# A one-core attention kernel: the first weights moved behind the first x on SP's queue, all engine orders redrawn, statistics in four sets

## The chip, the core and the metric

The kernel runs on one core of a Trainium2 chip. The metric is the device time of one execution in microseconds, as the median of several runs. The core has a matrix engine (TensorE, PE in the profile; PEld is its weight load), a vector engine (VectorE, DVE), an activation engine (ScalarE, ACT), a general engine (GpSimd, POOL) and a queue engine that only issues transfers (SyncE, SP).

## What is computed

Eight batches of a 16 x 16 x 128 image go through two attention layers. Cut to what matters, with x of one batch as 256 tokens by 128 channels:

```python
h = group_norm(x, groups=32) * gn_scale + gn_bias       # statistics over 256 tokens x 4 channels
q, k, v = h @ wq + bq, h @ wk + bk, h @ wv + bv
x1 = x + softmax(q @ k.T * 128**-0.5) @ v @ wo + bo      # first layer
q, k, v = split(x1 @ w_qkv + b_qkv)                      # second layer, 8 heads of 16
ctx = softmax(k, over tokens).T @ v                      # per head
y = softmax(q, over 16 channels) @ ctx @ w_out + b_out
out = x1 + y * sigmoid(gamma) + beta
```

## The kernel before, in words

Everything is kept transposed: channels lie on the 128 partitions, the 256 tokens of a batch on the free axis. The first layer's weights are folded: `a_product` makes A = wq wk^T, `wvo_product` makes wv wo, so that per batch the first layer is u = A h (`u_product`), scores = u^T h (`s_product`), values (`val_product`), transposes of the probabilities (`p_transposes`) and `att_product`. Batch 0 runs in plain float32; the others split each float32 operand into a rounded high part and a rest (`h_high`, `h_low`, `u_high`, `u_low`, later `x1T_high`, `x1T_low`) and multiply in three passes (`split_product`, lines 989 to 992).

Per batch the work goes round all engines. DVE takes the channel statistics when x has landed (`channel_stats`, line 591) and spreads them (`spread_stats`); PE sums them over the channels of a group (`gather`); DVE aggregates (`group_stats`) and adds epsilon (`add_eps`); POOL raises to the power -0.5 (`set_rstd`, line 260); DVE normalises (`h_norm`, line 618). The batches are grouped for this in the sets of `STAT_SETS`: five before. After the scores, DVE takes the row maxima (`s_max`, line 629), ACT the exponentials (`s_exp`), DVE the reciprocal of their sum (`s_recip`), POOL or DVE scales the probabilities (`normal_probs`, line 273 on POOL), PE transposes them, ACT copies them back (`pT_copy`), PE multiplies with the values, and DVE adds x (`x1_sum`). The second layer follows in the same manner, for pairs of batches up to batch 5 and singly for 6 and 7, with `q_product`, `kT_product`, `v_product`, `ctx_product`, `m_product` and `y_product` on PE and `y_sum` and the store at the end.

Nothing schedules this at run time: the order on each engine is written out by hand, one list per engine, with semaphore waits between the steps. So an engine that waits holds up all that stands behind it in its own list. The PSUM banks that each product uses are in tables by batch (`U_PS`, `S_PS`, ...). SP's list issues x of the eight batches, then `w_vo` and `w_one`, then waits for each output and stores it. The first weights, `qk_s` (with the bias and scale vectors), are issued by ACT at its start (line 433). `turn_over` on PE is a matmul of zeros that only fills time.

Of the kernel before, what the change touches and what calls it, by code (L numbers as in the profile page):

```python
# [5 lines left out]
F32 = mybir.dt.float32  # L6
F32R = mybir.dt.float32r
ALU = mybir.AluOpType
# [13 lines left out]
def build(nc, xT, w_qk, w_vo, w_one, yT):  # L22
# [9 lines left out]
    STAT_SETS = [(0, 1), (1, 2), (2, 4), (4, 6), (6, 8)]  # L32
# [3 lines left out]
    with ExitStack() as ctx:  # L36
# [12 lines left out]
        neg_half = sb("neg_half", [P, J])  # L49
# [23 lines left out]
        rstd = sb("rstd", [P, B])  # L73
# [28 lines left out]
        A_PS = 2  # L102
        AB_PS = 4
        WVO_PS = 2
        VB_PS = 0
        YB_PS = 0
        GR_PS = 1
        GATHER_PS = [0, 3, 5, 7, 1]
        U_PS = [6, 1, 7, 4, 6, 3, 7, 1]
        S_PS = [3, 7, 2, 0, 4, 6, 2, 1]  # L110
        VAL_PS = [6, 6, 5, 4, 2, 5, 2, 7]
        ATT_PS = [1, 2, 3, 3, 4, 3, 2, 6]
        KT_PS = [0, 0, 7, 0, 4, 0, 2, 1]
        QT_PS = [5, 0, 4, 0, 6, 0, 0, 6]
        V_PS = [5, 0, 0, 0, 3, 0, 7, 0]
        KTR_PS = [6, 0, 5, 0, 5, 0, 7, 5]
        CTX_PS = [3, 1, 4, 0, 6, 1, 5, 4]
        M_PS = [3, 1, 5, 2, 3, 4, 7, 1]
        Y_PS = [7, 3, 4, 3, 6, 0, 5, 2]
        REST_PS = 5  # L120
# [37 lines left out]
        half_ready, eps_ready, ident_ready, groups_ready, heads_ready, sig_plus = (sem(n) for n in ("half_ready", "eps_ready", "ident_ready", "groups_ready", "heads_ready", "sig_plus"))  # L158
        rstd_ready, a_lo_ready, w1_lo_ready, h_lo_ready_pool, pn_ready_pool, qsh_ready = (sem(n) for n in ("rstd_ready", "a_lo_ready", "w1_lo_ready", "h_lo_ready_pool", "pn_ready_pool", "qsh_ready"))
        x1T_lo_ready_pool, x1b_ready_pool, q_ready_pool, sig_exp, a_ready, a_hi_ready = (sem(n) for n in ("x1T_lo_ready_pool", "x1b_ready_pool", "q_ready_pool", "sig_exp", "a_ready", "a_hi_ready"))  # L160
        u_ready, wvo_plain_ready, w1_hi_ready, wvo_ready, h_hi_ready_act, probs_ready = (sem(n) for n in ("u_ready", "wvo_plain_ready", "w1_hi_ready", "wvo_ready", "h_hi_ready_act", "probs_ready"))
        u_hi_ready, val_ready_act, pT_ready, x1T_hi_ready_act, qb_ready_act, kexp_ready = (sem(n) for n in ("u_hi_ready", "val_ready_act", "pT_ready", "x1T_hi_ready_act", "qb_ready_act", "kexp_ready"))
        v_ready, k_ready, qexp_ready, m_ready, place_ready, stats_ready = (sem(n) for n in ("v_ready", "k_ready", "qexp_ready", "m_ready", "place_ready", "stats_ready"))
        bq_ready, spread_ready, sig_ready, mv_ready, a_scaled_ready, h_ready = (sem(n) for n in ("bq_ready", "spread_ready", "sig_ready", "mv_ready", "a_scaled_ready", "h_ready"))
        a_bias_ready, veps_ready, smax_ready, h_lo_ready_dve, val_ready_dve, s_inv_ready = (sem(n) for n in ("a_bias_ready", "veps_ready", "smax_ready", "h_lo_ready_dve", "val_ready_dve", "s_inv_ready"))
        u_lo_ready, h_hi_ready_dve, v_bias_ready, x1T_ready, x1T_lo_ready_dve, pn_ready_dve = (sem(n) for n in ("u_lo_ready", "h_hi_ready_dve", "v_bias_ready", "x1T_ready", "x1T_lo_ready_dve", "pn_ready_dve"))
        x1T_hi_ready_dve, qb_ready_dve, qt_ready, qmax_ready, kmax_ready, kinv_ready = (sem(n) for n in ("x1T_hi_ready_dve", "qb_ready_dve", "qt_ready", "qmax_ready", "kmax_ready", "kinv_ready"))
        y_bias0_ready, y_bias_ready, ctx_ready, x1b_ready_dve, qsum_ready, qinv_ready = (sem(n) for n in ("y_bias0_ready", "y_bias_ready", "ctx_ready", "x1b_ready_dve", "qsum_ready", "qinv_ready"))
        qT_ready, y_ready, q_ready_dve, eps_done, gr_done, a_done = (sem(n) for n in ("qT_ready", "y_ready", "q_ready_dve", "eps_done", "gr_done", "a_done"))
        gather_done, a_bias_done, u_done, wvo_done, s_done, v_bias_done = (sem(n) for n in ("gather_done", "a_bias_done", "u_done", "wvo_done", "s_done", "v_bias_done"))  # L170
        val_done, pT_done, att_done, qT_done, kT_done, v_done = (sem(n) for n in ("val_done", "pT_done", "att_done", "qT_done", "kT_done", "v_done"))
        ktr_done, y_bias_done, ctx_done, m_done, y_done = (sem(n) for n in ("ktr_done", "y_bias_done", "ctx_done", "m_done", "y_done"))
# [4 lines left out]
        @block.sync  # L177
        def _(sp):
            def load_x(b):
                sp.dma_start(xT_all[:, b, :], xT[b]).then_inc(x_in[b], 16)  # L180

            def load_vo():
                sp.dma_start(vo_s[:, :], w_vo).then_inc(vo_in, 16)

            def load_one():
                sp.dma_start(one_s[:, :], w_one).then_inc(one_in, 16)

            def store(b):
# [24 lines left out]
            sp.wait_ge(y_ready, 7)
            store(6)
            sp.wait_ge(y_ready, 8)
            store(7)
            sp.wait_ge(stored, 16 * B)

        @block.gpsimd
        def _(pool):  # L220
# [78 lines left out]
            pool.wait_ge(mv_ready, 2)  # L299
# [25 lines left out]
            pool.wait_ge(h_hi_ready_dve, 2)  # L325
            h_low(6)
            pool.wait_ge(s_inv_ready, 5)
            normal_probs(4)
            pool.wait_ge(s_inv_ready, 6)
            normal_probs(5)  # L330
            pool.wait_ge(s_inv_ready, 7)
            normal_probs(7)
            pool.wait_ge(qmax_ready, 1)
            q_shift(0, 2)
            pool.wait_ge(s_inv_ready, 8)
            normal_probs(6)
            pool.wait_ge(qmax_ready, 2)
            q_shift(2, 2)
            pool.wait_ge(x1T_hi_ready_dve, 3)
            x1T_low(5)  # L340
            pool.wait_ge(y_bias_ready, 1)
            x1_plus_bias(1)
            x1_plus_bias(2)
            x1_plus_bias(4)
            x1_plus_bias(0)
            x1_plus_bias(5)
            pool.wait_ge(qinv_ready, 1)
            q_normal(0, 2)
            pool.wait_ge(qinv_ready, 2)
            q_normal(2, 2)  # L350
            pool.wait_ge(qmax_ready, 3)
            q_shift(4, 2)
            pool.wait_ge(x1T_ready, 7)
            x1_plus_bias(7)
            pool.wait_ge(x1T_hi_ready_act, 4)
            x1T_low(7)
            pool.wait_ge(x1T_hi_ready_act, 5)
            x1T_low(6)
            pool.wait_ge(qmax_ready, 4)
# [9 lines left out]
        def _(act):  # L369
# [3 lines left out]
            def a_copy():  # L373
# [919 lines left out]
```

## Time and profile before

| | |
|---|---|
| runs | 59.1, 59.2, 59.27 us; median 59.2 |
| the profiled execution's own time | 59.3 us |
| its span in the profile | 57.3 us |
| DVE busy | 51.3 us, 90% of the span, 145 instructions |
| PE busy | 51.4 us, 90%, 345 matmuls |
| ACT busy | 38.4 us, 67% |
| POOL busy | 33.0 us, 58% |
| granted TensorE clock | full in all 40 slices of the span |

The 2.0 us between the span and the execution's own time lie around the program. A duration of one instruction in the trace holds its start-up and its drain, which overlap the neighbours on the same engine; the chain of waits gives each step only the time until the next one began, and so the pace.

### The profile page before, as it was taken

Reading aid. Unit: us, or ns where it says so; the run is one execution under the profiler, and the core shown is the slowest. Engines: PE = TensorE matmul, PEld = TensorE weight load, DVE = VectorE, ACT = ScalarE, POOL = GpSimd, SP = SyncE. Lnnn points to the kernel's source line nnn. Section 1 sums busy time; section 2 is a strip of 40 time slices with the busy share of each in tenths; the row PEclk is TensorE's granted clock in tenths of the full one; section 3 lists DMA queues with packets and bytes.
Section 4 is the critical chain, followed back from the end, with each engine's and each line's share of the span. In section 5 each row is a group of like instructions: output and inputs, shape, how many; then the busy total and the mean of one; then the engine's idle time right before and its main releaser. Section 6 shows DMA issues by size and latency. Waiting matters only on the chain.

```text
span 57.3 us, 1062 instructions
## 1 busy us (share of the span) xinstructions
PE 51.4 (90%) x345; PEld 46.2 (81%) x345; DVE 51.3 (90%) x145; ACT 38.4 (67%) x113; POOL 33.0 (58%) x54
## 2 busy tenths in 40 slices
PE   4979399999999999999999999599999999999900
PEld 4969159969999989896788999489999999999600
DVE  2455999999999999999999999999999999999940
ACT  1811217787799999784629999964995597766100
POOL 5791518999875950473009897997779053364000
PEclk9999999999999999999999999999999999999999
DMA  0679840000000000000000000000000502000273
GB/s 0 175 246 286 234 162 0 0 0 0 6 11 0 0 0 6 0 0 0 0 0 0 0 0 0 0 11 0 0 0 0 183 0 92 0 0 0 92 251 115
DMA packets 2740, 2.68 MB, mean 47 GB/s; under 512 B 304, under 2 KB 2608, under 8 KB 2736
## 3 DMA queue, kind: packets, MB, share of 16 engines
q1 hardware_dynamic: 2592, 2.49, 13.5%
q10 hardware_dynamic: 144, 0.14, 0.8%
q8 instruction: 2, 0.03, 0.3%
q14 instruction: 2, 0.02, 0.1%
HBM read 1.58 MB, written 1.05 MB: 46 GB/s over the span
## 4 chain that ended last, share of the span: by engine, by line
DVE 58%; PE 28%; DMA 6%; SPq 1%; issue 1%
DVE neg_smax L629 8%; DVE hT L618 6%; DMA xT_all<-in_x 6%; DVE x1T_lo L657 5%; PE bank L1075 5%; DVE uT_lo L642 5%; PE bank L1062 5%; DVE x1T L653 4%; PE bank L1083 4%; DVE stats L591 4%; PE bank L1080 3%; DVE y_all L706 3%; PE bank L1049 3%; DVE q_max L674 2%; DVE vals L636 2%; DVE q L671 2%
## 5 line engine op out<-in xcount | busy, mean ns | idle before, releaser
L273 POOL TENSOR_TENSOR probs<-probs,s_inv 128x512 f32<-128x512 f32 x7 | 7.5, 1077 | 7.7 <-DVE s_inv L639 7.5
L396 ACT ACTIVATE probs<-bank,neg_smax 128x256 f32<-128x256 f32 x16 | 7.4, 472 | 1.1 <-DVE neg_smax L629 1.0
L1049 PE MATMUL bank<-probsT,vals 128*128 128x256 f32 x32 | 8.1, 379 | 0.0
L407 ACT ACTIVATE probsT<-bank 128x512 f32<-128x512 f32 x8 | 4.8, 602 | 2.0 <-PE bank L1043 2.0
L1049 PEld LDWEIGHTS bank<-probsT,vals 128*128 128x128 f32 x32 | 5.6, 190 | 0.6
L277 POOL TENSOR_TENSOR q<-q,q_max 128x512 f32<-128x512 f32 (+1 forms) x5 | 4.5, 893 | 2.5 <-DVE q_max L674 2.4
L629 DVE TENSOR_REDUCE neg_smax<-bank 128x2 f32<-128x512 f32 x8 | 5.4, 676 | 0.0
L260 POOL TENSOR_TENSOR rstd<-mv,neg_half 128x2 f32<-128x2 f32 (+1 forms) x5 | 3.2, 649 | 3.3 <-DVE mv L610 1.8
L1043 PE MATMUL bank<-ident,probs 128*128 128x128 f32 x32 | 4.8, 272 | 0.0
L1037 PE MATMUL bank<-wvo,hT 128*128 128x128 f32 x32 | 4.7, 278 | 0.1
L591 DVE BATCH_NORM_STATS2 stats<-xT_all 128x6 f32<-128x256 f32 x8 | 3.2, 411 | 1.6 <-DMA xT_all<-in_x 1.6
L269 POOL TENSOR_TENSOR hT_lo<-hT,hT_hi 128x256 fp32r<-128x256 f32 x5 | 4.1, 831 | 0.8 <-DVE hT_hi L647 0.8
L990 PE MATMUL bank<-x1T_hi,w_hi 128*128 128x512 f32 (+1 forms) x10 | 3.9, 394 | 0.6 <-DVE x1T_lo L657 0.6
L990 PE MATMUL bank<-hT_hi,uT_hi 128*128 128x256 f32 x14 | 4.4, 314 | 0.0
L288 POOL TENSOR_TENSOR q<-q,q_inv 128x512 f32<-128x512 f32 (+1 forms) x4 | 3.4, 842 | 1.8 <-DVE q_inv L700 1.8
L1037 PEld LDWEIGHTS bank<-wvo,hT 128*128 128x128 f32 x32 | 4.1, 191 | 0.3 <-DVE hT L618 0.3
L1075 PE MATMUL bank<-k_exp,v 128*128 128x128 f32 x32 | 4.3, 278 | 0.0
L417 ACT ACTIVATE kT_exp<-bank,neg_kmax 128x256 f32<-128x256 f32 x8 | 3.8, 479 | 0.8 <-DVE neg_kmax L677 0.7
L1062 PEld LDWEIGHTS bank<-one_s,x1T 128*128 128x128 f32 x32 | 4.1, 191 | 0.2
L1062 PE MATMUL bank<-one_s,x1T 128*128 128x128 f32 x32 | 4.2, 275 | 0.0
L1083 PE MATMUL bank<-qT,m_s 128*128 128x256 f32 x16 | 4.2, 384 | 0.0
L1043 PEld LDWEIGHTS bank<-ident,probs 128*128 128x128 f32 x32 | 3.8, 140 | 0.3
(123 smaller groups left out, 166.3 us busy)
## 6 DMA issues: line engine op xcount, KB each, us to landing
xT_all<-in_x SPq DMA_DIRECT2D x8, 128.0 KB, 3.2
out_y<-y_all SPq DMA_DIRECT2D x8, 128.0 KB, 1.8
one_s<-in_w_one SPq DMA_DIRECT2D x1, 256.0 KB, 3.5
qk_s<-in_w_qk ACTq DMA_DIRECT2D x1, 134.0 KB, 2.8
vo_s<-in_w_vo SPq DMA_DIRECT2D x1, 128.0 KB, 3.3
```

Source lines behind the costliest of these rows:

```text
L273: pool.tensor_tensor(probs[:, b, :, :], probs[:, b, :, :], s_inv[:, b, :].unsqueeze(2).to_broadcast([P, J, L]), ALU.mult).then_inc(pn_read ...
L396: e = act.activation(probs[:, b, j, :], full(S_PS[b])[:, j, :], ACT.Exp, bias=neg_smax[:, b, j:j + 1], accum_out=s_sum[:, b, j:j + 1])
L407: act.activation(probsT[:, b, :, :], full(S_PS[b]), ACT.Copy).then_inc(pT_ready, 1)
L591: dve.bn_stats(stats[:, b, :], xT_all[:, b, :]).then_inc(stats_ready, 1)
L629: dve.tensor_reduce(neg_smax[:, b, :], full(S_PS[b]), AX_X, ALU.max, negate=True).then_inc(smax_ready, 1)
L990: pe.matmul(out_ps, w_hi, m_hi, start=True, stop=False)
L1037: m = pe.matmul(pairs(VAL_PS[b])[:, j, :], hT[:, b, j * P:(j + 1) * P], wvo[:, :], start=True, stop=True)
L1043: t = pe.transpose(full(S_PS[b])[:, k, j * P:(j + 1) * P], probs[:, b, j, k * P:(k + 1) * P], ident[:, :])
L1049: m = pe.matmul(wide(ATT_PS[b]), vals[:, b, k, :], probsT[:, b, k, :], start=(k == 0), stop=(k == J - 1))
L1062: m = pe.matmul(blocks(V_PS[b], n)[:, i, :], several(x1T, b, n)[:, i * P:(i + 1) * P], w1_v, start=True, stop=True)
L1075: m = pe.matmul(square(CTX_PS[b]), v1[:, b, j * C:(j + 1) * C], k_exp[:, b, j * C:(j + 1) * C], start=(j == 0), stop=(j == J - 1))
L1083: pe.matmul(wide(Y_PS[b]), m_s[:, b, :], qT[:, b, :], start=True, stop=True).then_inc(y_done, 1)
```

## The change

The first weights are issued by SP right behind x of batch 0, no longer by ACT beside it. The statistics go in four sets, (0), (1, 2), (3, 4), (5, 6, 7), in place of five. The lists of DVE, POOL, ACT and PE, the bank tables and the order of the stores are written anew. Some steps change their engine: `a_copy` and three of the eight `m_copy` go from ACT to DVE; three `val_copy`, two `x1T_high` and one `q_bias` go from DVE to ACT; two `x1T_low`, one `h_low` and one `q_normal` go from DVE to POOL, and one `x1_plus_bias` from POOL to DVE. PE gets five more `turn_over` matmuls. All products stay as they were. The core of the diff:

```diff
-    STAT_SETS = [(0, 1), (1, 2), (2, 4), (4, 6), (6, 8)]
+    STAT_SETS = [(0, 1), (1, 3), (3, 5), (5, 8)]
...
             load_x(0)
+            sp.dma_start(qk_s[:, :], w_qk).then_inc(qk_in, 16)
             load_x(1)
...
-            act.dma_start(qk_s[:, :], w_qk).then_inc(qk_in, 16)
...
+            def a_copy():
+                dve.tensor_scalar(a_plain[:, :], square(A_PS), SCALE, None, ALU.mult).then_inc(a_ready, 1)
...
+            def m_copy(b):
+                dve.tensor_scalar(m_s[:, b, :], square(M_PS[b]), k_inv[:, b:b + 1], None, ALU.mult).then_inc(m_ready_dve, 1)
```

PE's list at its start, before and now:

```diff
             eps_first(0)
+            turn_over(1)
             pe.wait_ge(qk_in, 16)
-            scale_rows()
             a_product()
...
+            u_product(0)
+            turn_over(5)
             pe.wait_ge(spread_ready, 3)
             gather(2)
-            pe.wait_ge(h_ready, 1)
-            u_product(0)
...
             pe.wait_ge(wvo_ready, 1)
-            pe.wait_ge(h_ready, 3)
-            val_product(3)
             val_product(2)
             val_product(0)
-            pe.wait_ge(h_lo_ready_dve, 1)
-            u_product(2)
-            pe.wait_ge(h_ready, 5)
-            val_product(4)
...
             val_product(1)
             pe.wait_ge(h_lo_ready_pool, 2)
+            u_product(2)
...
+            pe.wait_ge(h_ready, 4)
+            val_product(4)
+            pe.wait_ge(h_ready, 5)
+            val_product(3)
             pe.wait_ge(u_lo_ready, 1)
             s_product(2)
```

DVE from its first statistics to the first normalised batch (`BN_STATS` is `channel_stats`, `BN_AGGR` is `group_stats`), before:

```order
L591 BN_STATS stats<-xT_all 128x6
L594 TENSOR_SCALAR spread<-qk_s 128x1
L591 BN_STATS stats<-xT_all 128x6
L599 TENSOR_TENSOR spread<-stats,place 128x24 x2
L604 RECIPROCAL sig<-sig_d 128x1
L591 BN_STATS stats<-xT_all 128x6
L610 BN_AGGR mv<-bank 128x2
L614 SCALAR_TENSOR_TENSOR a_full<-bank,qk_s,a_plain 128x128
L610 BN_AGGR mv<-bank 128x2
L591 BN_STATS stats<-xT_all 128x6 x2
L599 TENSOR_TENSOR spread<-stats,place 128x48
L618 TENSOR_SCALAR hT<-xT_all,mv,rstd 128x256
```

and now:

```order
L603 BN_STATS stats<-xT_all 128x6
L606 TENSOR_SCALAR spread<-qk_s 128x1
L611 TENSOR_TENSOR spread<-stats,place 128x24
L603 BN_STATS stats<-xT_all 128x6
L616 RECIPROCAL sig<-sig_d 128x1
L619 TENSOR_SCALAR a_plain<-bank 128x128
L625 BN_AGGR mv<-bank 128x2
L603 BN_STATS stats<-xT_all 128x6
L629 SCALAR_TENSOR_TENSOR a_full<-bank,qk_s,a_plain 128x128
L611 TENSOR_TENSOR spread<-stats,place 128x48
L603 BN_STATS stats<-xT_all 128x6
L633 TENSOR_SCALAR hT<-xT_all,mv,rstd 128x256
```

Batch 0's statistics are spread before batch 1's are taken, `a_plain` is copied here, batch 2's statistics stand after the first aggregate in place of before it, and `a_bias` is no longer right behind `h_norm(0)`.

POOL from its first power to the first scaled probabilities and a little beyond, before:

```order
L260 TENSOR_TENSOR rstd<-mv,neg_half 128x1
L263 TENSOR_TENSOR a_lo<-a_full,a_hi 128x128
L260 TENSOR_TENSOR rstd<-mv,neg_half 128x2
L260 TENSOR_TENSOR rstd<-mv,neg_half 128x1
L266 TENSOR_TENSOR w_lo<-one_s,w_hi 128x256
L260 TENSOR_TENSOR rstd<-mv,neg_half 128x2
L269 TENSOR_TENSOR hT_lo<-hT,hT_hi 128x256 x2
L273 TENSOR_TENSOR probs<-probs,s_inv 128x512
L269 TENSOR_TENSOR hT_lo<-hT,hT_hi 128x256 x2
L260 TENSOR_TENSOR rstd<-mv,neg_half 128x2
```

and now:

```order
L261 TENSOR_TENSOR rstd<-mv,neg_half 128x1
L264 TENSOR_TENSOR a_lo<-a_full,a_hi 128x128
L261 TENSOR_TENSOR rstd<-mv,neg_half 128x2
L267 TENSOR_TENSOR hT_lo<-hT,hT_hi 128x256 x2
L261 TENSOR_TENSOR rstd<-mv,neg_half 128x2
L261 TENSOR_TENSOR rstd<-mv,neg_half 128x3
L271 TENSOR_TENSOR probs<-probs,s_inv 128x512
L267 TENSOR_TENSOR hT_lo<-hT,hT_hi 128x256 x3
L275 TENSOR_TENSOR w_lo<-one_s,w_hi 128x256
L271 TENSOR_TENSOR probs<-probs,s_inv 128x512 x2
```

The rest of the projection weights (`w_lo`) moves from ahead of the first `hT_lo` to behind the fifth, and the two last sets' powers stand together right before the first `probs`.

DVE around the first row maxima (`neg_smax`), with h of batches 4 and 3 behind it, before:

```order
L626 TENSOR_SCALAR mv<-mv 128x2
L618 TENSOR_SCALAR hT<-xT_all,mv,rstd 128x256 x3
L629 TENSOR_REDUCE neg_smax<-bank 128x2
L632 TENSOR_TENSOR hT_lo<-hT,hT_hi 128x256
L618 TENSOR_SCALAR hT<-xT_all,mv,rstd 128x256
L610 BN_AGGR mv<-bank 128x2 x2
L636 COPY vals<-bank 128x256
L639 RECIPROCAL s_inv<-s_sum 128x2
L636 COPY vals<-bank 128x256
```

and now:

```order
L644 TENSOR_REDUCE neg_smax<-bank 128x2
L647 TENSOR_TENSOR v_bias<-bank,qk_s 128x1
L625 BN_AGGR mv<-bank 128x2 x3
L638 TENSOR_SCALAR mv<-mv 128x3
L650 COPY vals<-bank 128x256
L653 RECIPROCAL s_inv<-s_sum 128x2
L633 TENSOR_SCALAR hT<-xT_all,mv,rstd 128x256 x2
L656 SCALAR_TENSOR_TENSOR y_bias<-bank,qk_s,sig 128x1
L660 SCALAR_TENSOR_TENSOR uT_lo<-bank,a_bias,uT_hi 128x256
```

Before, three h stand ahead of the first `neg_smax` and one right behind an `hT_lo`; now two h (batches 4 and 3) stand together, behind the last set's aggregates and the first reciprocal, and no `hT_lo` is near.

## Rows read from the trace of the kernel before

**Rows 1.** The page, part 1: busy time, share and instructions of each engine.

```profile
PE 51.4 (90%) x345; PEld 46.2 (81%) x345; DVE 51.3 (90%) x145; ACT 38.4 (67%) x113; POOL 33.0 (58%) x54
```

**Rows 2.** The chain that ended last, in order of time: start, us, what.

```profile
1.70 3.58 DMA xT_all<-in_x
...
10.98 0.60 DVE neg_smax L629
...
36.26 0.76 DVE x1T_lo L657
...
38.80 0.89 PE bank L1062 x8
...
53.22 1.78 DVE y_all L706 x4
```

**Rows 3.** The window from the first value product to the last y products.

```profile
10.40:53.20 42.80, 42.03 (x301) 38.59 (x300) 42.09 (x110) 34.35 (x103) 27.04 (x33) 1.00 0.03 10
```

**Rows 4.** The timeline of PE and PEld: start, us, engine, line, operation, tiles, shape, idle.

```profile
10.50 1.50 PE L1037 MATMUL bank<-wvo,hT 128*128 128x128 f32 x12
...
12.31 0.28 PE L992 MATMUL bank<-hT_hi,a_lo 128*128 128x256 f32 x1
12.71 0.71 PE L1037 MATMUL bank<-wvo,hT 128*128 128x128 f32 x4
...
20.35 0.19 PEld L990 LDWEIGHTS bank<-hT_hi,a_hi 128*128 128x128 f32 x1 [0.24 <-DVE hT_lo L632]
...
27.12 0.40 PE L992 MATMUL bank<-x1T_hi,w_lo 128*128 128x512 f32 x1
27.55 0.39 PE L990 MATMUL bank<-hT_hi,uT_hi 128*128 128x256 f32 x1
...
35.95 0.60 PE L1043 MATMUL bank<-ident,probs 128*128 128x128 f32 x4
37.16 0.47 PE L990 MATMUL bank<-x1T_hi,w_hi 128*128 128x512 f32 x1 [0.61 <-DVE x1T_lo L657]
```

**Rows 5.** The loads: SP's issues of x, their landing, DVE's first wait, the first weights.

```profile
0.80 3.72 SPq L180 DMA_DIRECT2D xT_all<-in_x  x8
...
DMA to landing us min/median/max: 2.6/3.2/3.6
...
3.47 0.43 DVE L591 BATCH_NORM_STATS2 stats<-xT_all 128x6 f32<-128x256 f32 x1 [1.05 <-DMA xT_all<-in_x]
...
qk_s<-in_w_qk ACTq DMA_DIRECT2D x1, 134.0 KB, 2.8
```

**Rows 6.** The timeline: DVE's SBUF operations beside POOL's, at two places.

```profile
9.44 0.55 POOL L260 TENSOR_TENSOR rstd<-mv,neg_half 128x1 f32<-128x1 f32 x1
9.51 0.73 DVE L618 TENSOR_SCALAR hT<-xT_all,mv,rstd 128x256 f32<-128x256 f32 x2
...
24.89 1.60 DVE L657 TENSOR_TENSOR x1T_lo<-x1T,x1T_hi 128x256 fp32r<-128x256 f32 x2
25.02 1.20 POOL L273 TENSOR_TENSOR probs<-probs,s_inv 128x512 f32<-128x512 f32 x1 [0.34 <-DVE s_inv L639]
```

**Rows 7.** Groups by line and shape: what the moved steps cost (busy us, mean ns).

```profile
L657 DVE TENSOR_TENSOR x1T_lo<-x1T,x1T_hi 128x256 fp32r<-128x256 f32 x5 | 3.2, 659 | 0.0
L691 DVE TENSOR_TENSOR ctxT<-bank,same_head 128x128 f32<-128x128 f32 x8 | 2.2, 282 | 0.1
L636 DVE COPY vals<-bank 128x256 f32<-128x256 f32 x4 | 1.6, 394 | 0.0
L668 DVE TENSOR_SCALAR qc<-bank,qk_s 128x512 f32<-128x512 f32 x1 | 0.7, 745 | 0.0
L288 POOL TENSOR_TENSOR q<-q,q_inv 128x512 f32<-128x512 f32 x2 | 2.1, 1061 | 0.8 <-DVE q_inv L700 0.8
L281 POOL TENSOR_TENSOR x1T_lo<-x1T,x1T_hi 128x256 fp32r<-128x256 f32 x3 | 2.2, 729 | 2.0 <-ACT x1T_hi L410 1.7 <-DVE x1T_hi L665 0.2
L260 POOL TENSOR_TENSOR rstd<-mv,neg_half 128x2 f32<-128x2 f32 x3 | 2.1, 711 | 1.4 <-DVE mv L626 1.4
```

More of the change, by code:

```diff
@@ L371, in gamma_exp @@
                 act.activation(sig_e[:, :], vec(GAMMA), ACT.Exp, scale=-1.0).then_inc(sig_exp, 1)
-            def a_copy():
-                act.activation(a_plain[:, :], square(A_PS), ACT.Copy, scale=SCALE).then_inc(a_ready, 1)
             def a_high():
@@ L410, in x1T_high, with v_copy @@
                 act.activation(x1T_hi[:, b, :], x1T[:, b, :], ACT.Copy).then_inc(x1T_hi_ready_act, 1)
+            def v_copy(b, n=1):
+                act.activation(several(v1, b, n), wide(V_PS[b], n), ACT.Copy).then_inc(v_ready, 1)
             def q_bias(b, n=1):
-                act.activation(several(qc, b, n), wide(QT_PS[b], n), ACT.Identity, bias=vec(BQ1)).then_inc(qb_ready_act, 1)
+                act.activation(several(qc, b, n), wide(QT_PS[b], n), ACT.Identity, bias=vec(BQ1)).then_inc(qb_ready, 1)
             def k_exp_t(b, n=1):
@@ L654, in x1_sum, with x1_plus_bias @@
                                          op0=ALU.add, op1=ALU.add).then_inc(x1T_ready, 1)
+            def x1_plus_bias(b):
+                dve.tensor_scalar(y_all[:, b, :], x1T[:, b, :], y_bias[:, :], None, ALU.add).then_inc(x1b_ready_dve, 1)
             def x1T_low(b):
@@ L768, in _ @@
[L768 to L779 removed]
+            dve.wait_ge(val_done, 2)
             val_copy(0)
@@ L1050, in att_product, with v_product @@
                 m.then_inc(att_done, 1)
+            def v_product(b, n=1):
+                for i in range(n * J):
+                    m = pe.matmul(blocks(V_PS[b], n)[:, i, :], several(x1T, b, n)[:, i * P:(i + 1) * P], w1_v, start=True, stop=True)
+                m.then_inc(v_done, 1)
             def q_product(b, n=1):
@@ L1058, in kT_product @@
                               several(x1T_lo, b, n)).then_inc(kT_done, 1)
-            def v_product(b, n=1):
-                for i in range(n * J):
-                    m = pe.matmul(blocks(V_PS[b], n)[:, i, :], several(x1T, b, n)[:, i * P:(i + 1) * P], w1_v, start=True, stop=True)
-                m.then_inc(v_done, 1)
             def k_transposes(b, n=1):
@@ L1153, in _ @@
             pe.wait_ge(u_lo_ready, 5)
-            s_product(5)
+            s_product(4)
+            pe.wait_ge(h_lo_ready_pool, 6)
+            u_product(6)
             pe.wait_ge(pT_ready, 2)
@@ L1226, in _ @@
-            q_product(7)
-            pe.wait_ge(m_ready, 3)
-            y_product(2)
-            pe.wait_ge(x1T_ready, 8)
-            v_product(6)
-            v_product(4, 2)
-            pe.wait_ge(x1T_lo_ready_pool, 3)
-            q_product(6)
+            ctx_product(0)
+            val_product(6)
+            val_product(7)
+            pe.wait_ge(ctx_ready, 1)
+            v_product(4, 2)
+            pe.wait_ge(val_ready_act, 7)
+            att_product(7)
+            ctx_product(3)
@@ new lines, in _ @@
+            m_product(1)
+            pe.wait_ge(ctx_ready, 2)
+            m_product(0)
+            att_product(6)
+            pe.wait_ge(m_ready_dve, 1)
+            y_product(1)
+            pe.wait_ge(m_ready_act, 1)
+            y_product(0)
+            ctx_product(2)
+            pe.wait_ge(x1T_lo_ready_pool, 4)
+            kT_product(7)
+            kT_product(4, 2)
+            pe.wait_ge(ctx_ready, 4)
+            m_product(2)
+            m_product(3)
+            q_product(7)
+            pe.wait_ge(m_ready_dve, 2)
```

840 lines of the change are left out of this document (400 added, 440 removed).

## The prediction, made before the changed kernel was run

> **What bounds the kernel now.** I read the page's busy shares first: PE and DVE are both at 90% of the span [rows 1], so neither is the bound by that number alone. The chain of waits splits the span. From x of batch 2, which lands at 5.28, 3.58 us after its issue, the chain stays on DVE up to `x1T_low(4)`, which ends at 37.02; then it runs through PE to the last products, and the last four `y_sum` close it [rows 2]. That reads as if DVE were the bound for 32 us. The window from the first value product at 10.50 on says otherwise: PE is busy for 42.03 of 42.80 us, DVE for 42.09 [rows 3, 4]. The ends of matmuls are modelled, so I also read starts against PE's pace: eight 128x128 passes take 0.89, 0.11 each [rows 2], and a pass of 256 or 512 columns, or of the split products, scales from its neighbours' starts. By that PE waits in four places: 0.28 before 12.71 (for h of batch 4), 0.24 before 20.35 (for `h_low(7)`), 0.20 before 27.55, 0.77 before 37.16 (for `x1T_low(4)`) [rows 4]. Together 1.5 us. So the chain follows DVE, but all that a faster DVE can give back after 10.50 is what PE waits for: 1.5 us, not DVE's own savings. After 37.16 PE has no such place.
>
> So the time is: start of the value products, plus PE's work, which the change does not cut, plus PE's waits, plus the tail.
>
> **Term A, the start of the value products.** SP issues eight x in 3.72 us, one per 0.47, and they land 2.6 to 3.6 us after the issue; x of batch 0 is what DVE waits for at 3.47, and the first weights take 2.8 [rows 5]. Behind x of batch 0 the weights are issued 0.43 later than now and land at about 4.0. Every later x is issued one place, 0.47, later: batch 1 at 1.70, batch 2 at 2.17. At 2.6 to 3.6 us each they land at 4.3 to 5.3 and 4.8 to 5.8. Before, batch 1 took the earlier place and batch 2 landed at 5.28. Let X be the start of batch 2's statistics. Now it also stands behind batch 1's statistics, the sigmoid, the copy of `a_plain` and the first aggregate, some 0.8 us of DVE work behind batch 1's landing: X lies between 5.1 and 6.05, and I take 5.5.
>
> From X, `h_norm(0)` needs four DVE steps and itself, 1.3 us at a pace of 0.2 to 0.33 a step (a statistic lasts 0.43 and two h 0.73 with 0.08 of overlap each [rows 5, 6]). Batch 0's statistics are then already aggregated, so POOL's power, 0.55 for one column [rows 6], is hidden beside these steps. Then PE: `u_product(0)` 0.44, five `turn_over` 1.1, the third gather 0.22, `wvo_product` 0.22, `s_product(0)` 0.88, `v_bias_product` 0.44, the last gather 0.22, at 0.11 for 128 columns and double for 256. That is 3.5, and 0.1 of latencies: X + 4.9, or 10.4. The five `turn_over` cost nothing only because DVE reaches the statistics that this gather needs at about X + 2.5 and ACT's `u_copy` is done at X + 3; if h of batch 0 comes late they are 1.1 us on the path. The last gather's statistics are spread at X + 4, ahead of their use. Batches 6 and 7 land late by 0.47 as well, behind DVE work that reaches them at X + 1.9 and X + 2.9; `w_vo` at about 8.3 meets a PE that wants it at 8.6. A = 10.4 - 10.5 = **-0.1**, with -0.5 and +0.45 as X's bounds.
>
> The Trainium skill says (DMA: Bandwidth & Descriptors, section "Issuing engines are not separate DMA queues") that loads started by different engines interleave on the same 16 engines, and that starting them from several saves only the issuer's time. By that the first x gains little by being alone, and the later ones lose 0.47: A = +0.45. No row before shows a first x alone.
>
> **Term B, PE's waits.** DVE loses three value copies (0.39 each), one 512-wide bias (0.75), two `x1T_low` and one `h_low` (0.4 of the 0.66 mean, see below), two casts (0.2 to 0.39, below the copy's size) and a 512-wide `q_normal` (near the 0.75 row), and gains three `m_copy` and `a_copy` (0.28 each, the mask's row) and one `x1_plus_bias` (0.39 at most) [rows 7]: 1.2 + 0.75 + 1.2 + 0.6 + 0.7 - 1.1 - 0.4, about 3 us less. POOL gets three low parts at 0.73 and one scaling at 1.06, less one `x1_plus_bias` and the power of one set (three columns are not in the trace; one and two take 0.55 and 0.71, so some 0.9): about 2.3 more on 33.0 [rows 1, 6, 7]. ACT gains three copies, two casts and a bias and loses three `m_copy`, `a_copy` and the issue: near 1.3 more on 38.4, hidden, since no part of the chain is on ACT.
>
> The other half of B is what DVE loses beside POOL. Two `x1T_low` take 1.60 where one starts 0.13 before a POOL `probs` of 1.20, and the second ends only after it: an operation of 0.4 was held for 0.8. But two h beside a power of 0.55 take 0.73, not held at all [rows 6]. The group's mean of 659 ns against 0.4 undisturbed shows how often it happens [rows 7]. Redrawing the order can save up to 0.8 at each such place; POOL's longer list works against it.
>
> Three of PE's four waits are for a DVE step that came late (`h`, `h_low`, `x1T_low`). After the change two of these low parts are in POOL's list or later in PE's, DVE has 3 us less to do, and PE still needs as long for what lies ahead of each. I take **B = -1.1**, three quarters of 1.5: the rest because `h_norm(4)` and `h_norm(3)` now come right before two value products, and `normal_probs` stands behind five more POOL steps. Bounds: -1.5 (all four gone) and 0 (as many new ones).
>
> **The tail.** The last four products were y of four batches in a row, and DVE's 1.78 for four `y_sum` matched them [rows 2]. Now two `m_product` and three y stand last; the last sum is still one step behind the last product. The stores follow each sum. 0, within 0.2.
>
> Hidden: the smaller memsets, the wider `neg_half`, ACT's missing issue (ACT waits for the weights anyway), the bank tables.
>
> **Sum.** The profiled execution took 59.3, 0.1 over the median of the runs (59.2), within their spread (59.1 to 59.27). 59.3 - 0.1 - 1.1 = 58.1, and I keep **58.1**.
>
> **Rivals.**
> *The loads decide (0.2).* X comes at its upper bound, since batch 1 takes the issue time after which batch 2 landed late. A = +0.45: 58.65. For: the 3.58 of that landing [rows 2]. Against: the same number of bytes lies ahead of batch 2 as before.
>
> *Held at h (0.2), slower.* The place is DVE's `h_norm(4)` and `h_norm(3)` between POOL's two powers and `normal_probs(0)`. If POOL gets to start `normal_probs(0)` before `h_norm(3)` has begun, h of batch 3 is held for 0.8 [rows 6], `val_product(3)` and, behind it, `s_product(2)` wait on PE, the next maxima are late, and the waits of before stay (B = 0): 59.3 - 0.1 + 0.8 = 60.0. It decides from the point where the first reciprocal comes before the third set's power is done. Against: both powers, 0.71 and some 0.9, stand ahead of `normal_probs(0)` in POOL's list, which leaves two h of 0.33 room.
> The Trainium skill (SBUF — State Buffer, section "Who interferes with whom") says that the first to issue keeps the shared port pair for its whole instruction and the other blocks fully. By that the power too would hold h, and this rival would be likely; the h beside a power in this trace was not held, so the trace does not agree for the power, and does for `probs`.
>
> *Nothing changes (0.1).* PE was full at 98%; new waits replace old ones one for one: 59.3.
>
> **How the numbers follow.** The forecast has 0.5, the load rival 0.2: both are faster by more than 0.3%, which is 0.18 us and about what a measurement of this kernel can tell from none. Faster 0.7, same 0.1, slower 0.2. The low end takes A, B and the tail at their best, 59.3 - 0.5 - 1.5 - 0.2 = 57.1; the high end of 59.7 takes in the load rival, no change, and the slower rival up to half its price. Above it I leave a chance of some 0.13, below some 0.05.
>
> **What would show it.** In the changed kernel's profile: batch 2's statistics at about 5.5; the first value product at about 10.4; the value products of batches 4 and 3 with no wait over 0.2 on PE; PE idle, starts against pace, below 0.5 up to `q_product(4, 2)`, which then starts near 36; DVE idle before it, as it no longer sets the pace; h beside powers at 0.33 to 0.41. Wrong if the first value product is after 10.9, if DVE operations are still held as often, or if PE's waits add up to 1.5 again.

## The result, and the profile after

The changed kernel takes 57.91 us, the median of four runs (57.28 to 58.17), against 59.23 before. The ratio is 0.974, with a 95% interval of 0.970 to 0.977: faster, by 1.3 us. Its profiled execution took 57.92 with a span of 55.8, so 2.1 us lie around the program, where it was 2.0.

The page: busy shares, the granted clock in 40 slices, and the chain of waits by engine, in shares of the span.

```profile
PE 51.6 (93%) x348; PEld 47.7 (86%) x348; DVE 47.0 (84%) x138; ACT 38.3 (69%) x115; POOL 34.5 (62%) x56
...
PEclk9999999999999999999999999999999999999999
...
PE 85%; DVE 5%; POOL 4%; issue 1%; POOLq 0%
```

DVE went from 51.3 to 47.0, POOL from 33.0 to 34.5, ACT stayed [rows 1]. The chain no longer runs along DVE up to 37 us [rows 2]. Its rows in order of time (start, us, what) show that it begins with POOL's masks and PE's first products, goes through DVE for a stretch and stays on PE from 7.27 on, up to the last sums:

```profile
2.87 0.53 POOL same_group L229
...
3.44 0.80 PE bank L989 x2
...
5.34 0.27 DVE mv L625
...
6.64 0.58 DVE hT L633
7.27 0.70 PE bank L1007 x2
7.96 0.56 PE bank L981 x5
8.52 0.44 PE bank L995 x2
...
10.73 1.40 PE bank L1031 x12
...
51.62 1.01 PE bank L1077 x4
52.66 0.92 DVE y_all L721 x2
```

The window that answers to [rows 3] (columns as there: PE, PEld, DVE, ACT, POOL):

```profile
10.40:53.20 42.80, 42.65 (x306) 39.59 (x305) 39.08 (x110) 34.66 (x107) 29.02 (x36) 1.00 0.05 16
```

DVE is 3.0 us less busy in it than before. PE's timeline at the two places of [rows 4] that matter most, the value products of batches 4 and 3 and `q_product(4, 2)`, has no releaser in brackets any more, and the latter starts at 35.51 where it was 37.16:

```profile
10.56 1.56 PE L1031 MATMUL bank<-wvo,hT 128*128 128x128 f32 x12
...
12.77 0.28 PE L986 MATMUL bank<-hT_hi,a_lo 128*128 128x256 f32 x1
12.97 1.16 PE L1031 MATMUL bank<-wvo,hT 128*128 128x128 f32 x8
...
35.15 0.60 PE L1040 MATMUL bank<-ident,probs 128*128 128x128 f32 x4
35.51 0.48 PE L984 MATMUL bank<-x1T_hi,w_hi 128*128 128x512 f32 x1
```

From the first value product to the end of the last sum it was 44.50 us (10.50 to 53.22 + 1.78), and is 43.02 (10.56 to 52.66 + 0.92): 1.48 less. PE has the same 303 matmuls in that stretch, in both kernels 162 with 128 columns, 123 with 256 and 18 with 512, and the granted clock is full in both, so what went is waiting.

### The profile page after: what moved, and what is told of

Read it like the earlier page. It is cut to its first block, busy times and chain, and to the rows that moved or that the text cites. A ratio compares the mean times of both kernels' runs of the same rounds, so it can differ in the third digit from the quotient of the medians.

```text
span 55.8 us, 1059 instructions
## 1 busy us (share of the span) xinstructions
PE 51.6 (93%) x348; PEld 47.7 (86%) x348; DVE 47.0 (84%) x138; ACT 38.3 (69%) x115; POOL 34.5 (62%) x56
## 4 chain that ended last, share of the span: by engine, by line
PE 85%; DVE 5%; POOL 4%; issue 1%; POOLq 0%
PE bank L1046 12%; PE bank L984 8%; PE bank L985 8%; PE bank L986 8%; PE bank L1031 7%; PE bank L1069 7%; PE bank L1051 6%; PE bank L1040 6%; PE bank L1077 6%; PE bank L1074 3%; PE bank L1064 3%; PE bank L995 2%; DVE y_all L721 2%; PE bank L1019 2%; PE bank L989 1%; PE bank L981 1%
## 5 line engine op out<-in xcount | busy, mean ns | idle before, releaser
L289 POOL TENSOR_TENSOR q<-q,q_inv 128x512 f32<-128x512 f32 (+1 forms) x5 | 4.4, 884 | 1.7 <-DVE q_inv L712 1.7
L1069 PE MATMUL bank<-k_exp,v 128*128 128x128 f32 x32 | 4.8, 277 | 0.0
L278 POOL TENSOR_TENSOR y_all<-x1T,y_bias 128x256 f32<-128x256 f32 x5 | 3.2, 633 | 2.5 <-DVE x1T L671 2.4
L671 DVE SCALAR_TENSOR_TENSOR x1T<-bank,v_bias,xT_all 128x256 f32<-128x256 f32 x8 | 3.7, 468 | 1.2 <-PE bank L1046 1.2
L984 PE MATMUL bank<-x1T_hi,w_hi 128*128 128x512 f32 (+1 forms) x10 | 4.6, 458 | 0.0
L981 PE MATMUL bank<-const-float32-0.0 128*128 128x256 f32 x15 | 3.7, 403 | 0.8 <-PEq L1269 0.8
L1069 PEld LDWEIGHTS bank<-k_exp,v 128*128 128x128 f32 x32 | 4.3, 191 | 0.1
L261 POOL TENSOR_TENSOR rstd<-mv,neg_half 128x2 f32<-128x2 f32 (+2 forms) x4 | 2.8, 707 | 2.4 <-DVE mv L638 1.2
L416 ACT ACTIVATE x1T_hi<-x1T 128x256 fp32r<-128x256 f32 x7 | 3.0, 433 | 1.9 <-DVE x1T L671 1.9
```

The costliest lines, as they stand in the source:

```text
L984: pe.matmul(out_ps, w_hi, m_hi, start=True, stop=False)
L1069: m = pe.matmul(square(CTX_PS[b]), v1[:, b, j * C:(j + 1) * C], k_exp[:, b, j * C:(j + 1) * C], start=(j == 0), stop=(j == J - 1))
```

## The experiments

### Head: loads and filler matmuls

**e1** takes the first part of the change back: ACT issues the weights again.

```diff
             load_x(0)
-            sp.dma_start(qk_s[:, :], w_qk).then_inc(qk_in, 16)
...
+            act.dma_start(qk_s[:, :], w_qk).then_inc(qk_in, 16)
             act.activation(table_load[:, :], nc.const_aps.tensor(0.0, [P, 1], F32), ACT.Exp)
```

> The changed kernel with the first weights issued by ACT again, beside x of batch 0, and all else kept. Theory (the order is the gain: after the first value product at 10.73 PE has no wait left, and the changed chain begins with POOL's group mask and the first products, not with a load): the weights land at 3.5 to 3.7 in place of 3.79, x of batch 1 some 0.3 earlier, the first value product stays within 0.15 of 10.73, time 57.9 within 0.2. Rival (x of batch 0 alone is a part of the gain): the first statistics move from 2.90 back to 3.4 and the first value product with them, time 58.2 to 58.4.

Measured: 57.83 us. Batch 0's statistics start at 3.44 instead of 2.90, and all of that is made up by 5.3 us. DVE's timeline with the weights on ACT:

```profile
3.44 0.43 DVE L603 BATCH_NORM_STATS2 stats<-xT_all 128x6 f32<-128x256 f32 x1 [1.02 <-DMA xT_all<-in_x]
...
5.34 0.27 DVE L625 BATCH_NORM_AGGREGATE mv<-bank 128x2 f32<-128x24 f32 x1
5.52 0.37 DVE L603 BATCH_NORM_STATS2 stats<-xT_all 128x6 f32<-128x256 f32 x1
```

Those of the kernel after:

```profile
2.90 0.43 DVE L603 BATCH_NORM_STATS2 stats<-xT_all 128x6 f32<-128x256 f32 x1 [0.48 <-DMA xT_all<-in_x]
3.82 0.15 DVE L606 TENSOR_SCALAR spread<-qk_s 128x1 f32<-128x1 f32 x1 [0.49 <-DMA qk_s<-in_w_qk]
...
5.34 0.27 DVE L625 BATCH_NORM_AGGREGATE mv<-bank 128x2 f32<-128x24 f32 x1
5.52 0.37 DVE L603 BATCH_NORM_STATS2 stats<-xT_all 128x6 f32<-128x256 f32 x1
```

With x of batch 0 alone in front, its statistics gain half an us, and then DVE waits half an us for the weights. The aggregate stands at 5.34 in both, since it waits for a gather of PE, and the chain leads back from there to POOL's masks and not to a load. The Trainium skill ("DMA: Bandwidth & Descriptors", section "Issuing engines are not separate DMA queues") says that loads started by different engines interleave on the same 16 engines; the 0.54 us that the first statistics lose with the weights issued beside x agrees with that.

**e4** makes the same move alone in the kernel before.

```diff
             load_x(0)
+            sp.dma_start(qk_s[:, :], w_qk).then_inc(qk_in, 16)
             load_x(1)
...
-            act.dma_start(qk_s[:, :], w_qk).then_inc(qk_in, 16)
```

> The kernel before with that one part of the change alone: the first weights on SP's queue behind x of batch 0. Theory (the order is the gain): DVE's unbroken chain there begins with x of batch 2, which is issued 0.47 later; it lands between 0 and 0.45 later, time 59.2 to 59.7. Rival (x of batch 0 alone is a part of the gain): 58.9 or less.

Measured: 59.26 us, ratio 0.998 (0.994 to 1.001). No difference that the runs can tell. The gain does not come from the place of this load.

**e2** leaves out the five `turn_over` of the change, which compute nothing.

```diff
             u_product(0)
-            turn_over(5)
```

> The changed kernel without the five matmuls of zeros between the first u product and the third gather. Theory: they lie from 7.96 to 8.52 on the chain, but the statistics that the gather needs are spread only at 8.42 and the copy of u ends at 8.88, so PE gains 0.1 to 0.2: 57.7 to 57.9, and the granted clock stays at full. Rival 1 (they are on the path in full, 0.56): 57.4. Rival 2 (they hold the clock up): the granted clock falls after 8 us and the kernel is slower by 0.5 or more.

Measured: 57.85 us, the first value product at 10.57, the granted clock full in all slices. In these runs the five matmuls cost nothing and give nothing.

### Who sets the pace

**e5** and **e6** put the same three idle reductions on DVE, in the kernel after and in the one before.

```diff
+            def ballast(i):
+                dve.tensor_reduce(ballast_out[:, i, :], xT_all[:, 0:2, :], AX_X, ALU.max)
...
             s_max(3)
+            ballast(0)
...
             s_max(5)
+            ballast(1)
...
             k_max(0, 2)
+            ballast(2)
```

> The kernel after, with three idle reductions added on VectorE (two blocks of x, 128x512 in SBUF, some 0.6 to 0.7 us each, their results unused), behind the score maxima of batches 3 and 5 and behind the first k_max; nobody waits for them but what VectorE does next. Theory (with the change TensorE sets the end from 7.3 us on, and VectorE now has idle time in front of the second layer): at most a third of the 2 us of ballast reaches the end, 57.9 to 58.5 us. Rival (VectorE still sets the pace of the first layer and the change merely gave it less work): nearly the whole of it reaches the end, 59.3 to 59.9 us, with waits on TensorE ahead of q_product(4, 2) that VectorE ends.

> The kernel before, with the same three reductions at the same places. Theory (before, the chain of waits up to 37 us was VectorE's, as its rows say): most of the 2 us reaches the end, 60.3 to 61.2 us, q_product(4, 2) starts 1 to 2 us later than 37.2 and no other wait on TensorE takes its place. Rival (TensorE was already the only bound and its waits have other causes): 59.3 to 59.7 us, as little as in the kernel after.

Measured: 58.09 us after, 60.66 before, in ratios to the kernel before 0.980 (0.977 to 0.982) and 1.022 (1.019 to 1.026). The three reductions lasted 2.0 us together in both. In the kernel after, `q_product(4, 2)` comes 0.25 late; in the kernel before, it comes 1.26 late, and 1.3 us reach the time. PE's timeline in the kernel before with the reductions:

```profile
36.84 0.60 PE L1050 MATMUL bank<-ident,probs 128*128 128x128 f32 x4
38.42 0.47 PE L997 MATMUL bank<-x1T_hi,w_hi 128*128 128x512 f32 x1 [0.98 <-DVE x1T_lo L658]
```

So before, DVE had no slack ahead of this product, and now it has. That does not yet say that taking work from DVE would have brought the product forward, nor whether the slack came from less work or from the order.

### Less work, or the order around GpSimd

A step of DVE is called held here when it takes clearly longer than the same step elsewhere in the trace while a step of GpSimd runs beside it.

**e10** gives the kernel before a part of the relief alone: one bias goes to ACT, which is idle there.

```diff
+            act.wait_ge(qT_done, 1)
+            q_bias(0, 2)
             act.wait_ge(pT_done, 6)
             pT_copy(5)
...
-            dve.wait_ge(qT_done, 1)
-            q_bias(0, 2)
...
-            dve.wait_ge(qb_ready_dve, 1)
+            dve.wait_ge(qb_ready_act, 1)
             q_turn(0, 2)
```

> The kernel before with one part of the change alone: q_bias(0, 2), 0.75 us of VectorE at 28.13, goes to ScalarE, which is idle there (28.16 to 29.71). Theory (before, VectorE's list set when x1T_low(4) came, and with it TensorE's wait of 0.77 before 37.16): x1T_low(4) and q_product(4, 2) come 0.5 to 0.75 earlier, 58.5 to 58.8 us. Rival (TensorE was the only bound and VectorE's work is not what its waits hang on): 59.1 to 59.3.

Measured: 59.39 us, ratio 1.003 (1.000 to 1.006). The theory missed. The timeline of DVE and two rows of PE:

```profile
34.62 0.48 DVE L655 SCALAR_TENSOR_TENSOR x1T<-bank,v_bias,xT_all 128x256 f32<-128x256 f32 x1
...
35.54 0.72 DVE L696 TENSOR_SCALAR y_all<-x1T,y_bias 128x256 f32<-128x256 f32 x1
36.19 0.83 DVE L659 TENSOR_TENSOR x1T_lo<-x1T,x1T_hi 128x256 fp32r<-128x256 f32 x1
...
33.55 1.03 PE L1049 MATMUL bank<-probsT,vals 128*128 128x256 f32 x4
...
37.16 0.47 PE L990 MATMUL bank<-x1T_hi,w_hi 128*128 128x512 f32 x1 [0.59 <-DVE x1T_lo L659]
```

The turn of the bias's result starts 0.31 earlier than before (28.81 for 29.12), but `x1_sum(4)` needs `att_product(4)` of PE, which ends at 34.58 (34.56 before), and starts at 34.62 as before (34.60). From there on all is the same: the cast on ACT, `x1_plus_bias(3)`, `x1T_low(4)`, PE's wait. The 0.75 us that DVE lost was not what PE waited for. By these rows DVE and PE came to this sum within some 0.05 us of each other before, which fits that more work on DVE (e6) delays it and less work does not bring it forward.

**e11** only swaps two steps of DVE in the kernel before.

```diff
-            dve.wait_ge(y_bias_ready, 1)
-            x1_plus_bias(3)
             dve.wait_ge(x1T_hi_ready_act, 3)
             x1T_low(4)
+            dve.wait_ge(y_bias_ready, 1)
+            x1_plus_bias(3)
```

> The kernel before with one swap on VectorE: x1T_low(4) ahead of x1_plus_bias(3), which took 0.72 at 35.55 and was followed by an x1T_low(4) of 0.83, both beside x1_plus_bias steps of GpSimd. Theory (an order around the held steps is worth what TensorE waits for): x1T_low(4) starts when ScalarE's cast ends (35.61), is held by the GpSimd step of 35.50 to 36.11 and ends at 36.2 to 36.5 instead of 37.01; TensorE's wait of 0.77 falls to 0.2 or less, 58.6 to 58.9 us. Rival (the swap only moves the delay to what now comes behind x1_plus_bias(3)): another wait opens later on TensorE, 59.1 to 59.3.

Measured in the profile (DVE, POOL, PE):

```profile
35.52 0.78 DVE L657 TENSOR_TENSOR x1T_lo<-x1T,x1T_hi 128x256 fp32r<-128x256 f32 x1
36.22 0.70 DVE L694 TENSOR_SCALAR y_all<-x1T,y_bias 128x256 f32<-128x256 f32 x1
...
35.41 1.99 POOL L285 TENSOR_TENSOR y_all<-x1T,y_bias 128x256 f32<-128x256 f32 x3
...
36.45 0.47 PE L990 MATMUL bank<-x1T_hi,w_hi 128*128 128x512 f32 x1
```

The step is held all the same (0.78 where 0.83 was); it gains because the other held step, `x1_plus_bias(3)` with 0.70, now stands behind it. `q_product(4, 2)` comes 0.71 earlier in the trace (0.62 from the first value product on), its wait is 0.2, and the span is 56.8 in the profile and in the median of twelve runs, against 57.3 in the median of 23 of before. The device time does not show it: 59.26, ratio 0.996 (0.992 to 1.000), since what lies outside the span scattered from 1.9 to 3.2 us in these runs, where it was 1.8 to 2.2 in the 23 of before. Why it did stays open; one run of before on another occasion had 3.1 too (60.38 with a span of 57.3). On the span the theory holds; as a gain in time it is not shown.

**e12** is the mirror in the kernel after: one swap, the same work on every engine.

```diff
-            dve.wait_ge(x1T_hi_ready_act, 4)
-            x1T_low(4)
             dve.wait_ge(qexp_ready, 1)
             q_sums(0, 2)
+            dve.wait_ge(x1T_hi_ready_act, 4)
+            x1T_low(4)
```

> The kernel after with one swap on VectorE: q_sums(0, 2) ahead of x1T_low(4), which in the kernel after runs at 34.64 to 35.06, between two GpSimd steps. The amount of work on every engine is the same. Theory (what the change won at this place it won by where the step stands between GpSimd's, not by VectorE's shorter list): behind q_sums (0.68) the step falls into GpSimd's q_shift(2, 2), which starts at 34.72 or 34.80 and takes 1.06, is held until 35.8 to 35.9 and ends at 35.9 to 36.2; q_product(4, 2) starts at 36.0 to 36.3 instead of 35.51, and 0.4 to 0.8 us reach the end: 58.3 to 58.7 us. Rival (VectorE now has 3 us less to do, which is what counts): the step ends by 35.8 at the latest and 0 to 0.3 reach the end, 57.9 to 58.2.

Measured: 58.59 us (58.55 to 58.96), ratio to before 0.989 (0.985 to 0.993): about 0.7 of the change's 1.3 us is gone. The kernel after, DVE and POOL:

```profile
34.64 0.41 DVE L678 TENSOR_TENSOR x1T_lo<-x1T,x1T_hi 128x256 fp32r<-128x256 f32 x1
34.97 0.68 DVE L706 TENSOR_REDUCE q_sum<-q 128x32 f32<-128x512 f32 x1
...
33.73 0.73 POOL L281 TENSOR_TENSOR x1T_lo<-x1T,x1T_hi 128x256 fp32r<-128x256 f32 x1
34.80 1.17 POOL L285 TENSOR_TENSOR q<-q,q_max 128x512 f32<-128x512 f32 x1 [0.35 <-DVE q_max L700]
```

With the swap, DVE, POOL and PE:

```profile
34.65 0.67 DVE L706 TENSOR_REDUCE q_sum<-q 128x32 f32<-128x512 f32 x1
35.23 0.91 DVE L678 TENSOR_TENSOR x1T_lo<-x1T,x1T_hi 128x256 fp32r<-128x256 f32 x1
...
34.81 1.06 POOL L285 TENSOR_TENSOR q<-q,q_max 128x512 f32<-128x512 f32 x1 [0.34 <-DVE q_max L700]
...
36.29 0.47 PE L984 MATMUL bank<-x1T_hi,w_hi 128*128 128x512 f32 x1 [0.53 <-DVE x1T_lo L678]
```

In the kernel after the step begins in the gap between two POOL steps (34.46 to 34.80) and takes 0.41; POOL's next one then takes 1.17 instead of 1.06. Behind `q_sums` it falls into that step, lasts until after its end (35.87), and PE waits. Of the 1.09 us by which the step ends later (36.14 for 35.05), 0.59 is its place behind `q_sums` and 0.50 the hold. The rival, that DVE's shorter list is what counts, falls at this place.

### Held at h

**e3** makes the slower rival of the prediction happen: POOL scales batch 0's probabilities ahead of the power of the last set.

```diff
+            pool.wait_ge(s_inv_ready, 1)
+            normal_probs(0)
             pool.wait_ge(veps_ready, 3)
             set_rstd(3)
-            pool.wait_ge(s_inv_ready, 1)
-            normal_probs(0)
```

> The changed kernel with POOL's first normal_probs moved ahead of the last set's power, so that it starts near 12.6, before DVE's h of batch 3 at 12.83. Theory (PE has no slack and DVE's SBUF operations are held beside a POOL probs): h of batch 3 is held for 0.7 to 0.9, the value product of batch 3 waits some 0.5 on PE, and that wait reaches the end whole: 58.3 to 58.7. Rival (the wait is made up later): 57.9 within 0.2. Rival (DVE is not held): h of batch 3 stays at 0.4 us and nothing changes.

Measured: 58.4 us (58.17 to 59.21), ratio 0.984 (0.980 to 0.987). DVE, POOL and PE:

```profile
12.22 1.44 DVE L633 TENSOR_SCALAR hT<-xT_all,mv,rstd 128x256 f32<-128x256 f32 x2
...
12.39 1.13 POOL L271 TENSOR_TENSOR probs<-probs,s_inv 128x512 f32<-128x512 f32 x1 [0.61 <-DVE s_inv L653]
...
13.72 0.71 PE L1031 MATMUL bank<-wvo,hT 128*128 128x128 f32 x4 [0.34 <-DVE hT L633]
```

Two h take 1.44 where they took 0.72, `val_product(3)` waits, and 0.5 us reach the end: from the first value product (10.27 in this profile) to `q_product(4, 2)` (35.74) it is 25.47, against 24.95 in the kernel after. There the two engines miss each other by 0.1 us, DVE and then POOL:

```profile
12.52 0.72 DVE L633 TENSOR_SCALAR hT<-xT_all,mv,rstd 128x256 f32<-128x256 f32 x2
...
11.38 1.58 POOL L261 TENSOR_TENSOR rstd<-mv,neg_half 128x2 f32<-128x2 f32 x2
12.93 1.20 POOL L271 TENSOR_TENSOR probs<-probs,s_inv 128x512 f32<-128x512 f32 x1
```

The second h starts at 12.83, 0.1 ahead of POOL's probabilities, and is not held; nor are the two held by the powers beside them.

### A shorter head, and a fifth set

**e8** lets PE reach the value products earlier: DVE, ACT and PE take steps of the head in another order, and the five `turn_over` go.

```diff
             h_norm(0)
+            dve.wait_ge(a_bias_done, 1)
+            a_bias_copy()
...
-            a_bias_copy()
             spread_stats(2)
...
-            turn_over(5)
...
             wvo_copy()
+            wvo_scaled()
...
-            pe.wait_ge(spread_ready, 4)
-            gather(3)
             pe.wait_ge(wvo_ready, 1)
+            pe.wait_ge(h_ready, 3)
             val_product(2)
+            pe.wait_ge(spread_ready, 4)
+            gather(3)
```

> The kernel after with a shorter head: a_bias_copy() right behind h_norm(0), no turn_over(5), wvo_scaled() ahead of h_high(1), and gather(3) behind val_product(2). The first value product should start near 10.0 instead of 10.56, since the wait for a_bias (8.30 in the profile of the kernel after) and the two gathers ahead of it go. Theory (from there on TensorE alone sets the end): most of these 0.5 us reach the end if h_norm(4) and h_norm(3), 12.52 and 12.83 now, come 0.3 to 0.5 earlier too, 57.4 to 57.6 us. Rival (VectorE and GpSimd decide again as soon as TensorE is ahead of them): a wait of 0.3 to 0.6 us opens before val_product(4) or u_product(2), and the time stays at 57.8 to 58.0; slower still, up to 58.4, if the probabilities of batch 0 now start ahead of h_norm(3), as where they were put ahead on purpose.

Measured: 57.9 us. The first value product starts at 10.28, 0.28 earlier; `val_product(4)` at 13.05, 0.08 later than in the kernel after. DVE's chain to h of batch 4 had not moved:

```profile
10.15 0.69 DVE L637 TENSOR_SCALAR mv<-mv 128x2 f32<-128x2 f32 x1
10.75 0.68 DVE L643 TENSOR_REDUCE neg_smax<-bank 128x2 f32<-128x512 f32 x1
...
12.60 0.72 DVE L632 TENSOR_SCALAR hT<-xT_all,mv,rstd 128x256 f32<-128x256 f32 x2
```

**e9** is e8 with one thing more: the held `add_eps(2)` of 0.69 goes from ahead of the maxima to behind them.

```diff
-            dve.wait_ge(mv_ready, 3)
-            add_eps(2)
             dve.wait_ge(s_done, 1)
             s_max(0)
             dve.wait_ge(v_bias_done, 1)
             v_bias_sum()
+            dve.wait_ge(mv_ready, 3)
+            add_eps(2)
```

> The kernel with the shorter head (e8_earlier_values), and on VectorE s_max(0) and v_bias_sum() ahead of add_eps(2), which took 0.68 there (0.14 to 0.17 elsewhere) beside GpSimd's h_low(1), with s_max(0) behind it at 10.75. Theory (what kept that run from its gain was this one held step: s_max(0), the exponentials, the reciprocal and h_norm(4) hang on it one after the other): s_max(0) starts near 10.1, the reciprocal of batch 0 near 11.9, h_norm(4) then waits for the third set's power alone and starts at 12.3 to 12.4 instead of 12.60; TensorE's wait before val_product(4) shrinks and the time is 57.5 to 57.7 us. Rival (the third power, which comes later by as much as add_eps(2) does, decides): h_norm(4) at 12.6 or later, 57.8 to 58.1.

Measured: 57.85 us; the rival was right in what decides and in the time. `s_max(0)` starts at 10.17, but `add_eps(2)` is held behind it instead, the power that needs it ends at 12.35, and `h_norm(4)` starts at 12.51, as in the kernel after (12.52):

```profile
10.17 0.68 DVE L643 TENSOR_REDUCE neg_smax<-bank 128x2 f32<-128x512 f32 x1
...
10.83 0.74 DVE L637 TENSOR_SCALAR mv<-mv 128x2 f32<-128x2 f32 x1
```

**e7** has a fifth set again, batch 7 in one of its own (a fifth spread, gather, `add_eps` and power; the last two gathers share a bank).

```diff
-    STAT_SETS = [(0, 1), (1, 3), (3, 5), (5, 8)]
+    STAT_SETS = [(0, 1), (1, 3), (3, 5), (5, 7), (7, 8)]
```

> The kernel after with five sets of statistics, batch 7 in one of its own: one gather more on TensorE (0.22 us) ahead of the first value product, one add_eps more on VectorE (0.14 to 0.17 us) and one power more on GpSimd (0.56 us, the larger one 0.15 shorter), so that normal_probs(0) starts some 0.4 later than 12.93. Theory (TensorE is the bound; what comes to its queue counts): 0.1 to 0.4 us slower, 58.0 to 58.3, and normal_probs(0) still clear of h_norm(3). Rival (fewer sets are worth nothing by themselves): 57.9.

Measured: 58.31 us, 0.4 slower, at the edge of what was expected, and by another step. The second spread of the pair is held beside POOL's `h_low` (0.70 us from 10.04; the set's own spread in the kernel after takes 0.17), PE waits for it, and the first value product starts at 11.35, 0.79 late:

```profile
9.98 0.76 DVE L613 TENSOR_TENSOR spread<-stats,place 128x48 f32<-128x48 f32 x2
...
10.80 0.71 PE L1002 MATMUL bank<-spread,same_group 128*128 128x128 f32 x4 [0.29 <-DVE spread L613]
```

Of these 0.79 only 0.33 is left at `q_product(4, 2)` (35.84 for 35.51): PE's small waits of the kernel after, some 0.7 us of starts against pace from the first value product on, shrink to some 0.4 here, by an estimate from the starts. DVE is later too, h of batch 4 at 12.86 for 12.52, so e7 does not delay PE alone. With e8 and e9, where PE alone comes earlier by 0.3 and nothing is won, this points to PE and DVE being tied up to some 13 us. None of these versions beats the kernel after by more than the measurement can tell.

## Why the prediction was right, and where not

The time forecast was 58.1, in a range of 57.1 to 59.7; it is 57.91. By its terms:

**What bounds.** The reading that a faster DVE can give back only what PE waits for held: DVE had 3.0 us less work in the window, and 1.48 came back, the whole of the 1.5 that was counted in the four places of [rows 4].

**Term A**, forecast -0.1, is +0.06. Batch 2's statistics, the X of the sum, start at 5.52 (5.5 forecast), the first value product at 10.56 (10.4). The sizes are right, but in part by luck. The sum took X from the landings of x and DVE's work behind them; in the profile X follows the aggregate at 5.34, which waits for PE, and when e1 moves the first statistics by 0.54, X stays at 5.52. From X on, errors cancel. The five `turn_over` were priced at 1.1; the chain has them at 0.56, 0.11 each, and e2 shows them hidden. In return, the way from X to the end of `h_norm(0)` took 1.7 for 1.3 (that h lasted 0.66, beside a step of POOL), `u_product(0)` 0.70 for 0.44, and the third gather 0.44 for 0.22.

**Term B**, forecast -1.1, is -1.48, and mis-sized by the quarter that was kept for new waits: none came that counts. `val_product(4)`, named as one of them, waits some 0.1. Of its two reasons, the second (redrawing the order around held steps) is what the runs bear out at the largest place, the 0.77 before `q_product(4, 2)`: moving one step past another there shifts that product by 0.6 to 0.8 us and the span by 0.5 (e11) and 0.7 (e12). The first reason, that DVE has 3 us less to do, was given too much: taking 0.75 off DVE at 28.1 moved that wait by nothing (e10), because a step in between waits for PE. The `x1T_low` of DVE, five before and three after, show the order's work; min, median and max in ns:

```profile
L657 DVE TENSOR_TENSOR x1T_lo<-x1T,x1T_hi x5: 399/425/1230, 21.5 to 36.2; 128x256 fp32r<-128x256 f32 x5
...
L678 DVE TENSOR_TENSOR x1T_lo<-x1T,x1T_hi x3: 415/416/417, 21.1 to 34.6; 128x256 fp32r<-128x256 f32 x3
```

None of the three is held, where the mean of five was 659 [rows 7]. The same holds for DVE at large: of its 128x256 steps in SBUF (h, casts, low parts, `x1_plus_bias`) nine of 22 lasted over 0.5 us before, and three of 18 after, 0.66, 0.91 and 0.70. How the other 0.7 of B divides between less work and order was not tried place by place.

The lists of ACT and POOL were forecast to grow by 1.3 and 2.3 us. They went from 38.4 to 38.3 and from 33.0 to 34.5. The profile of the kernel after shows no wait of PE for either of them behind the first value product, so nothing of the time rests on this miss.

**The tail.** 0 was forecast; the last sum's end to the span's end is 2.3 before and 2.2 after, and 0.1 more lies outside the span. Together nothing.

**Rivals.** *The loads decide* fell: A stayed, and e1 and e4 show that the issue is worth nothing either way. That x of batch 0 gains little by being alone did not come out: its statistics start 0.57 earlier than in the kernel before (2.90 for 3.47). But nothing that counts hangs on them. *Held at h* was right as a mechanism and did not happen, by 0.1 us; its price was put at 0.8 with all waits of before staying (60.0), and e3 measures 0.5 on a kernel whose other waits stay away (58.4). Its main ground against, that two powers stand ahead of `normal_probs(0)`, is what decided. *Nothing changes* fell.

## What to carry to other kernels

Where a wait of the bounding engine ends at a step of another one, follow that step's own inputs back before crediting a shorter list: if one of them is a product of the bounding engine itself, relief ahead of it can be lost, as in e10. For steps that two engines can hold for each other, compare min, median and max of the same step; if they differ, moving the step past its neighbour can be worth more than moving it to another engine, and one swap in either kernel tests it. Two engines that are tied are found by moving each alone, as e6 and e10 do with DVE and e8 with PE.

## What was not expected of the hardware

Tiny steps of DVE were held as long as large ones: `add_eps` [128x2] took 0.66 to 0.74 beside POOL's `h_low` of some 0.72, and 0.14 to 0.17 elsewhere; a spread of [128x24] took 0.70 (e7), and 0.17 in the kernel after. Reductions were held in none of the rows read: the maxima took 0.68 beside the same `h_low`, `q_sums` 0.67 beside `q_shift`. And POOL's power, 0.85 long, held neither h that ran beside it. The Trainium skill ("SBUF — State Buffer", section "Who interferes with whom") has it that the one of DVE and GpSimd that issues first blocks the other fully, and that reductions do not contend; the held steps and the reductions here agree. For the power, by which it would have h wait for the whole instruction, these traces differ, and the measured 0.72 for two h decides.
